# One kernel, three edits in its expert stage: query statistics between two sums, a normalisation on ScalarE, expert numbers folded in halves

## The chip, the cores and the metric

The program runs on 1 core of one Trainium2 chip. The metric is the time of one execution of the whole program on the device, in microseconds (us), lower is better. Before the change three runs took 5042.84, 5046.30 and 5049.78 us; the median is 5046.3 us.

## The reference, cut to what matters

The model is a convolution and attention layer over a 2 x 512 x 32 x 32 image, then an attention layer and a product-key expert layer over its 2048 tokens of 512 channels. The change touches the expert layer alone:

```python
def _L1_ffn_ref(hidden_states, Wq, bq, ln_g, ln_b, keys0, keys1, expert_down, expert_up):
    B, S, D, O = (1, 2048, 512, 512)
    H, QD, K, PK = (8, 256, 16, 256)
    q = (hidden_states @ Wq.T + bq).reshape(b, s, H, QD)
    mu = jnp.mean(q, axis=-1, keepdims=True)
    var = jnp.mean((q - mu) ** 2, axis=-1, keepdims=True)
    q = (q - mu) / jnp.sqrt(var + 1e-05) * ln_g + ln_b
    q0, q1 = (q[..., :HALF], q[..., HALF:])
    s0 = jnp.einsum('bshq,eq->bshe', _l2norm(q0), _l2norm(keys0))
    s1 = jnp.einsum('bshq,eq->bshe', _l2norm(q1), _l2norm(keys1))
    sc0, ix0 = jax.lax.top_k(s0, K)
    sc1, ix1 = jax.lax.top_k(s1, K)
    cs = (sc0[..., :, None] + sc1[..., None, :]).reshape(b, s, H, K * K)
    ci = (ix0[..., :, None] + ix1[..., None, :]).reshape(b, s, H, K * K)
    fs, pos = jax.lax.top_k(cs, K)
    fi = jnp.take_along_axis(ci, pos, axis=-1)
    w = jax.nn.softmax(fs, axis=-1)
    inner = jnp.einsum('bsd,bshkd->bshk', hidden_states, expert_down[fi])
    act = jax.nn.gelu(inner, approximate=False)
    return jnp.einsum('bshk,bshko->bso', act * w, expert_up[fi])
# called as: t = t + _L1_ffn_ref(_ln_t(t), ...), with _ln_t a layer normalisation over the 512 channels
```

A token's query is normalised per head, compared with two lists of 256 keys, the best 16 of each list are paired, the best 16 pairs are kept, and the sum of a pair's two key numbers is the number of the expert. An expert number is at most 510, so 512 experts are in play.

## The kernel before, in words

The program is one long hand-ordered sequence for each engine, tied together by semaphores; on an engine instructions run in the order written, and a wait holds everything behind it. The expert stage is the last one and starts some 3780 us into the span. It works on 16 tiles of 128 tokens, tile by tile in "turns" that are software-pipelined: in turn i the engines choose the experts of tile i, prepare the queries of tile i+1 and finish the expert sums of tile i-1.

One turn, engine by engine (names are functions of the kernel):

- **PE (TensorE)**, `turn` at L1961: `inner(i)`, the products of the tile with all 512 down-rows (32 matmuls, L1958); `hidden(i+1)`, four transposes of the normalised next tile HX (L1884); `queries(i+1)`, 40 matmuls of 512 columns into PSUM banks 0 to 3 (L1892, L1894); `experts(i-1)`, 128 matmuls of 12 columns in eight groups of 16 (L1939), which spread each token's weights over the 512 experts; `outputs(i-1)` (L1948, L1950), which waits for the amounts; `scores(i+1)` (L1900, L1907, L1911); `picks(i)`, four transposes (L1921, L1922) that wait for the weights of tile i. In `experts` the seventh group waits until the first sum has been read, since it writes the same PSUM bank again (L1935), and the sixth to eighth wait for one-hots from ScalarE (L1927).
- **DVE (VectorE)**, `turn` at L1429: `normalise(i+1)`, which writes HX (L1348); `weights_and_one_hots(i-1)` (L1403 to L1413), which waits for the picks; the first half of the best-16 search over the 16 score rows (L1370, L1375, L1379); `others` (L1438), given below; the second half of the search (L1370, L1375); the pairing and the best 16 pairs (L1465 to L1496); then the expert numbers: POS2 holds the place of each chosen pair, EQ compares the places with 0, 1, 2, ... in 16 bits (L1501; 20 candidates a pick for the first eight picks, 54 for the last eight, 64 picks each a row), EQ is multiplied by the candidates' key sums CI16 (L1507) and each row is summed to one number in FIF (L1510 over 64 x 20, L1511 over 64 x 54); from FIF come the high and low part of the expert number, then the weights, and the last instruction (L1519) releases `picks`.
- **ACT (ScalarE)**, `turn` at L987: `stage_row` copies the tile of turn i-1 to RT (L937); `hidden` copies the transposed HX out of PSUM (L920) once PE has made it; `one_hot` makes the one-hots of the last three groups (L976, L979); `gelu` (L985), which waits for the amounts; `normalise_queries` (L927), which waits for the query statistics' shifts; `write_out` (L934), `affine_and_squares` (L943, L946), `exponentials` (L950), the copies of the scores (L958, L963), `keep_numbers` (L968).

The order inside `others` of the kernel before:

```python
if not first:
    for d in range(3):
        sums(i - 1, d)
if not last:
    ins = query_stats(i + 1)
if not first:
    sums(i - 1, 3)
    amounts(i - 1)
```

`sums(i, d)` (L1420) waits for 32(d+1) of the 128 expert matmuls and reduces their bank; `query_stats` (L1386, L1389, L1391) waits for the last matmul of `queries`; `amounts` (L1427) needs all four sums. Behind them come the square roots (L1453, L172 to L178) and the shifts (L1394). Turn 0 has no sums, the last turn no query statistics.

`Steps` makes an instruction signal a semaphore and the engine wait for it, so `step(ins)` is the place where a result must be there before the next instruction starts; instructions without it may overlap a little. Everything in SBUF that is named here lies in one tensor, "arena" in the rows.

Of the kernel before, what the change touches and what calls it, by code (L numbers as in the profile page):

```python
# [21 lines left out]
ALU = mybir.AluOpType  # L22
ACT = mybir.ActivationFunctionType
AX_X = mybir.AxisListType.X
# [8 lines left out]
TILES = TOK // P  # L33
# [30 lines left out]
CAND, CAND1 = (sum(rows * cols for _, rows, cols in rectangles(n)) for n in (TOPK, FIRST))  # L64
# [116 lines left out]
def build(nc, A, out):  # L181
    ctx = ExitStack()
    with ctx:
        def sem(name):
            return ctx.enter_context(nc.semaphore(name))
# [24 lines left out]
        def at(off, n, dt=F32):  # L210
            x = ar[:, off:off + n]
            return x if dt == F32 else x.bitcast(dt)
# [47 lines left out]
        T = at(8192, 8192).rearrange("p (t c) -> p t c", t=TILES)  # L260
# [10 lines left out]
        MVA = at(44032, 32).rearrange("p (t a) -> p t a", a=2)  # L271
# [27 lines left out]
        EQ = [at(32768 + a, HEADS * FIRST * c // 2, F16).rearrange("p (n c) -> p n c", c=c) for a, c in ((0, CAND1), (640, CAND))]  # L299
# [9 lines left out]
        HX = at(40960, 512)  # L309
# [24 lines left out]
        GS = at(6624, 512).rearrange("p (t e) -> p t e", e=EL)  # L334
        IOTA16 = at(7136, 32, F16)
        FIF = at(7264, 128)
        ONES = at(7904, 128)

        def dram(name, shape, dt=F32):
# [122 lines left out]
        s_kt_mm = sem("kt_mm")  # L462
        s_kt_out = sem("kt_out")
        s_hx_ready = sem("hx_ready")
        s_ht_mm = sem("ht_mm")
        s_hs_done = sem("hs_done")
        s_in_mm = sem("in_mm")
# [224 lines left out]
        def _(act):  # L692
# [8 lines left out]
            for n in range(CC * NBLK):  # L701
                c, k = divmod(n, NBLK)
                i, h = 2 * c + k // 2, k % 2
# [6 lines left out]
                                 bias=v("dw_b")).then_inc(s_gel_done, 1)  # L710
# [21 lines left out]
            for g in range(2):  # L732
                h = slice(GD * g, GD * g + GD)
                nc.scalar.activation(KBD[h, :, h], ps[h, 6, :].rearrange("p (i j) -> p i j", i=IMG), ACT.Copy,
                                     scale=SCALE).then_inc(s_kv_ready, 1)
# [77 lines left out]
            with act.Fori(0, TILES // 2) as it:  # L813
                for k in range(2):
                    i = it * 2 + k
                    act.wait_ge(s_xt2_mm, i + 1 + 1)
                    for c in range(CC):
                        nc.scalar.activation(XNT[:, c, bass.ds(i * P, P)], ps[:, 2 + k, c * P:(c + 1) * P], ACT.Identity,
                                             bias=v("in_b")[:, c:c + 1], scale=v("in_g")[:, c:c + 1]).then_inc(s_xnt_done, 1)
# [65 lines left out]
            for u in range(UNITS):  # L885
                n = QT * u
# [30 lines left out]
            def hidden(t):  # L917

                act.wait_ge(s_ht_mm, t + 1)
                nc.scalar.copy(HS.rearrange("p k t -> p (k t)"), ps[:, 4, :]).then_inc(s_hs_done, 1)  # L920

            def normalise_queries(t, first=False):
                act.wait_ge(s_qs_ready, t + 1)
                if not first:
                    act.wait_ge(s_len_mm, t)
                for h in range(HEADS):
                    ins = nc.scalar.activation(QB[:, 2 * P * h:2 * P * (h + 1)], ps[:, h // 2, 2 * P * (h % 2):2 * P * (h % 2 + 1)], ACT.Identity,  # L927
                                               scale=sc[:, 96 + h:97 + h], bias=sc[:, 120 + h:121 + h])
                ins.then_inc(s_qa_done, 1)
# [56 lines left out]

            def turn(i, first=False, last=False):  # L987

                if not first:
                    stage_row(i - 1)  # L990
                if not last:
                    act.wait_ge(s_in_mm, i + 1)
                    hidden(i + 1)
                if not first:
                    one_hot(i - 1)
                gelu(i, first)
                if not last:
                    normalise_queries(i + 1)
                if not first:
                    write_out(i - 1)  # L1000
                if not last:
                    affine_and_squares(i + 1)
                exponentials(i)
                if not last:
                    scores(i + 1)
                keep_numbers(i)

            hidden(0)
            act.wait_ge(s_kt_mm, 1)
            nc.scalar.copy(KT.rearrange("p a e -> p (a e)"), ps[:, 7, :]).then_inc(s_kt_out, 1)  # L1010
# [13 lines left out]
        def _(dve):  # L1024
            step = Steps(dve, s_dve_step)
# [20 lines left out]
            t = [T18[:, s, :] for s in range(3)]  # L1046
# [9 lines left out]
            for tap in range(TAPS * TAPS):  # L1056
                y, x = divmod(tap, TAPS)
                first = y * PAD_COLS + x
# [36 lines left out]
            for part in range(3):  # L1095
                for a in range(2):
                    src = D2.rearrange("p (i a x) -> p i a x", i=IMG, a=2)[:, :, a, :]
                    ins = nc.vector.tensor_copy(FS[:, 3 * a + part, :, :], src)
# [4 lines left out]
                if part < 2:  # L1103
                    for a in range(2):
                        src = D2.rearrange("p (i a x) -> p i a x", i=IMG, a=2)[:, :, a, :]
                        ins = nc.vector.tensor_tensor(src, src, FS[:, 3 * a + part, :, :], ALU.subtract)
# [68 lines left out]
            with dve.Fori(0, NBLK) as k:  # L1175
                for o in range(CC):
                    dve.wait_ge(s_op_mm, k * CC + (o + 1))
                    x = X[:, o, bass.ds(k * BLK, BLK)]
                    nc.vector.scalar_tensor_tensor(x, ps[:, o, :], v("out_b")[:, o:o + 1], x, ALU.add, ALU.add).then_inc(s_x1_done, 1)
            dve.wait_ge(s_x1_done, 16 + 1)  # L1180
            for c in range(CC):
                for k in range(NBLK):
                    ins = nc.vector.bn_stats(bnst[:, k, :], X[:, c, k * BLK:(k + 1) * BLK])
# [26 lines left out]
            for k in range(NBLK):  # L1210
# [5 lines left out]
                for o in range(CC):  # L1216
                    x = X[:, o, k * BLK:(k + 1) * BLK]
# [122 lines left out]
            rsqrt(nc, step, sc[:, 32:48], MV4[:, :, 1], EPS, sc[:, 0:16], sc[:, 16:32])  # L1340
            step(nc.vector.tensor_copy(MVA[:, :, 0], MV4[:, :, 0]))
            step(nc.vector.tensor_copy(MVA[:, :, 1], sc[:, 32:48]))
            def token_rows(i):
                return T[:, bass.ds(i, 1), :].rearrange("p a c -> p (a c)")

            def normalise(t):
                x = token_rows(t)
                nc.vector.tensor_scalar(HX, x, MVA[:, bass.ds(t, 1), 0], MVA[:, bass.ds(t, 1), 1], ALU.subtract, ALU.mult).then_inc(s_hx_ready, 1)  # L1348

            normalise(0)  # L1350

            dve.wait_ge(s_d_in, 128)
            step(nc.vector.tensor_tensor(KSQ, KRAW, KRAW, ALU.mult))
# [63 lines left out]
            def sums(i, d):  # L1417

                dve.wait_ge(s_g_mm, i * 4 + (d + 1))
                nc.vector.tensor_reduce(GS[:, 2 * TG * d:2 * TG * (d + 1), :], ps[:, SUM_BANKS[d], 0:2 * TG * 12].rearrange("p (t a e) -> p t e a", a=3, e=EL),  # L1420
                                        AX_X, ALU.add).then_inc(s_sum_done, 1)
# [6 lines left out]

            def turn(i, first=False, last=False):  # L1429

                if not last:
                    normalise(i + 1)
                if not first:
                    weights_and_one_hots(i - 1)
                dve.wait_ge(s_sc_out, i * 2 + 2)
# [1 line left out]

                def others():  # L1438
                    if not first:
                        for d in range(3):  # L1440
                            sums(i - 1, d)
                    if not last:
                        ins = query_stats(i + 1)
                    if not first:
                        sums(i - 1, 3)
                        amounts(i - 1)
                    if last:
                        dve.wait_ge(s_len_out, i + 1)
                        rsqrt(nc, step, sc[:, 104:120], sc[:, 48:64], 0.0, sc[:, 0:16], sc[:, 24:40])
                    else:  # L1450
                        step(ins)
                        dve.wait_ge(s_len_out, i + 1)
                        step(nc.vector.tensor_copy(sc[:, 104:120], sc[:, 48:64]))  # L1453
                        roots(nc, step, sc[:, 96:120], sc[:, 0:24], sc[:, 24:48])
                        shifts()
                    inverse_lengths()
# [48 lines left out]
                for n, cand in enumerate((CAND1, CAND)):  # L1505
                    eq = EQ[n].rearrange("p (h k) c -> p h k c", h=HEADS)
                    ins = nc.vector.tensor_tensor(eq, eq, CI16[n].unsqueeze(2).broadcast_to([P, HEADS, FIRST, cand]), ALU.mult)  # L1507
                step(ins)
                fif = FIF.rearrange("p (a n) -> p a n", a=2)
                nc.vector.tensor_reduce(fif[:, 0], EQ[0], AX_X, ALU.add)  # L1510
                step(nc.vector.tensor_reduce(fif[:, 1], EQ[1], AX_X, ALU.add))  # L1511
                step(nc.vector.tensor_scalar(PICK[:, 1, :], FIF, 1.0 / EL, 0.5 / EL - 0.5, ALU.mult, ALU.add))
                step(nc.vector.tensor_scalar(PICK[:, 1, :], PICK[:, 1, :], ROUND, -ROUND, ALU.add, ALU.add))
                step(nc.vector.scalar_tensor_tensor(PICK[:, 2, :], PICK[:, 1, :], -float(EL), FIF, ALU.mult, ALU.add))
# [541 lines left out]
```

## Time and profile before

| | |
|---|---|
| median of three runs | 5046.3 us |
| the profiled execution's own time | 5045.76 us |
| its span, first to last instruction | 5043.7 us |
| mean granted TensorE clock, share of 2.4 GHz | 0.897 |
| busy over the whole span | PE 85%, DVE 73%, ACT 53%, POOL 11% |
| chain that ended last, whole span | PE 74%, DVE 18%, ACT 3%, issue 3%, DMA 1% |

The 40 slices of the page are 126 us each; a digit is the busy share in tenths. The expert stage is the last ten digits of each line:

```
PE   3999999999999999999579967789856777777773
DVE  7788888888888888888442240434376999999997
ACT  1677777777777777777211122233312544554453
PEclk7999999999999999999789987889877787778786
```

Idle times in the rows are those of the engine ahead of an instruction, with what ended them ("<-PE psum L1939" means that a matmul of line 1939 did); "issue" is time in which the engine waited for nothing that the profile shows.

### The profile page before, as it was taken

Reading aid. Unit: us, or ns where it says so; the run is one execution under the profiler, and the core shown is the slowest. Engines: PE = TensorE matmul, PEld = TensorE weight load, DVE = VectorE, ACT = ScalarE, POOL = GpSimd, SP = SyncE. Lnnn points to the kernel's source line nnn. Section 1 sums busy time; section 2 is a strip of 40 time slices with the busy share of each in tenths; the row PEclk is TensorE's granted clock in tenths of the full one; section 3 lists DMA queues with packets and bytes.
Section 4 is the critical chain, followed back from the end, with each engine's and each line's share of the span. In section 5 each row is a group of like instructions: output and inputs, shape, how many; then the busy total and the mean of one; then the engine's idle time right before and its main releaser. Section 6 shows DMA issues by size and latency. Waiting matters only on the chain.

```text
span 5043.7 us, 69926 instructions
## 1 busy us (share of the span) xinstructions
PE 4279.8 (85%) x22650; PEld 2596.1 (51%) x22656; DVE 3673.9 (73%) x7727; ACT 2654.4 (53%) x3976; POOL 563.1 (11%) x317
## 2 busy tenths in 40 slices
PE   3999999999999999999579967789856777777773
PEld 2555555555555555555248854445424555555553
DVE  7788888888888888888442240434376999999997
ACT  1677777777777777777211122233312544554453
POOL 1122222222222222221020000000010000000000
PEclk7999999999999999999789987889877787778786
DMA  1000000000000000000110000000100000000000
GB/s 42 2 3 2 3 2 3 3 2 3 2 3 3 2 3 2 3 3 2 51 58 1 1 9 0 24 13 13 53 14 6 5 2 4 4 2 4 4 4 5
DMA packets 39950, 45.63 MB, mean 9 GB/s; under 512 B 20152, under 2 KB 29371, under 8 KB 38591
## 3 DMA queue, kind: packets, MB, share of 16 engines
q1 hardware_dynamic: 39152, 43.90, 2.8%
q8 instruction: 50, 0.82, 0.1%
q10 hardware_dynamic: 720, 0.68, 0.0%
q14 instruction: 28, 0.23, 0.0%
HBM read 35.76 MB, written 8.80 MB: 9 GB/s over the span
## 4 chain that ended last, share of the span: by engine, by line
PE 74%; DVE 18%; ACT 3%; issue 3%; DMA 1%; DVEq 0%; SPq 0%; ACTq 0%; POOLq 0%; POOL 0%
PE psum L1613 12%; PE psum L1624 10%; PE psum L1615 9%; PE psum L1614 9%; PE psum L1894 4%; PE psum L1779 3%; PE psum L1599 3%; PE psum L1699 2%; PE psum L1700 2%; PE psum L1701 2%; DVE arena L1375 2%; DVE arena L1370 2%; PE psum L1812 2%; PE psum L1958 2%; PE psum L1939 2%
## 5 line engine op out<-in xcount | busy, mean ns | idle before, releaser
L1120 DVE SCALAR_TENSOR_TENSOR h_parts<-psum,h_parts 128x1024 fp32r<-128x1024 f32 x1024 | 1206.2, 1219 | 345.4 <-ACT h_parts L743 345.4
L743 ACT ACTIVATE h_parts<-psum 128x1024 fp32r<-128x1024 f32 x1024 | 994.9, 1024 | 556.5 <-PE psum L1599 556.5
L1613 PE MATMUL psum<-h_parts,w_parts 128*128 128x512 f32 x2044 | 900.2, 440 | 2.5 <-DVE h_parts L1120 2.5
L1615 PE MATMUL psum<-h_parts,w_parts 128*128 128x512 f32 x2044 | 808.5, 396 | 0.0
L1614 PE MATMUL psum<-h_parts,w_parts 128*128 128x512 f32 x2044 | 800.7, 392 | 0.0
L1127 DVE TENSOR_SCALAR arena<-psum,vec 128x512 f32<-128x512 f32 x1024 | 740.6, 751 | 2.7 <-PE psum L1615 1.2
L749 ACT ACTIVATE arena<-psum,vec 128x512 f32<-128x512 f32 x1024 | 698.9, 691 | 6.0 <-PE psum L1615 2.7
L1613 PEld LDWEIGHTS psum<-h_parts,w_parts 128*128 128x128 f32 x2044 | 382.1, 187 | 612.0 <-issue 450.7
L656 POOL TENSOR_TENSOR arena<-arena 128x1024 bf16<-128x1024 bf16 x256 | 487.8, 1906 | 1873.3 <-PE psum L1599 1207.0
L1624 PE MATMUL psum<-arena 128*32 128x512 f32 x4096 | 545.5, 605 | 0.9 <-ACT arena L749 0.9
L1615 PEld LDWEIGHTS psum<-h_parts,w_parts 128*128 128x128 f32 x2044 | 383.7, 188 | 90.1
L1614 PEld LDWEIGHTS psum<-h_parts,w_parts 128*128 128x128 f32 x2044 | 385.6, 189 | 43.2
L1911 PE MATMUL psum<-arena 128*128 128x256 f32 x512 | 168.4, 501 | 135.6 <-ACT arena L958 97.3
L1894 PE MATMUL psum<-arena 128*128 128x512 f32 x512 | 230.9, 594 | 0.0
L976 ACT ACTIVATE late<-arena 128x128 bf16<-128x128 f32 x768 | 229.1, 387 | 0.0
L1699 PE MATMUL psum<-h_parts,w_high_parts 128*128 128x512 f32 x512 | 202.6, 396 | 25.0 <-DVE h_parts L1197 24.7
L794 ACT ACTIVATE arena<-psum,vec 128x512 f32<-128x512 f32 x64 | 44.0, 687 | 326.0 <-PE psum L1701 326.0
L1911 PEld LDWEIGHTS psum<-arena 128*128 128x128 f32 x512 | 129.6, 259 | 166.8 <-ACT arena L958 98.6
L1599 PE MATMUL psum<-arena 32*128 32x512 bf16 x2048 | 202.2, 385 | 2.7 <-ACT arena L736 2.7
L1271 DVE TENSOR_REDUCE sc<-psum 128x1 f32<-128x256 f32 (+5 forms) x128 | 80.8, 673 | 167.4 <-PE psum L1812 167.4
L1375 DVE FIND_INDEX8 arena<-arena 128x8 uint32<-128x256 f32 x512 | 202.5, 419 | 0.0
L1700 PE MATMUL psum<-h_parts,w_high_parts 128*128 128x512 f32 x512 | 202.1, 395 | 0.0
(289 smaller groups left out, 5408.8 us busy)
## 6 DMA issues: line engine op xcount, KB each, us to landing
arena<-feature_parts SPq DMA_DIRECT2D x512, 2.2 KB
arena<-in_mlp_w SPq DMA_DIRECT2D x2, 4096.0 KB, 15.2
arena<-in_qkv_a SPq DMA_DIRECT2D x8, 768.0 KB, 4.3
arena<-in_x SPq DMA_DIRECT2D x4, 1024.0 KB, 9.9
position_bias<-arena SPq DMA_DIRECT2D x256, 16.0 KB
arena<-position_bias SPq DMA_DIRECT2D x8, 512.0 KB, 3.5
arena<-in_f_q_w SPq DMA_DIRECT2D x1, 4096.0 KB
out_x<-arena SPq DMA_DIRECT2D x16, 256.0 KB, 2.3
```

The lines of the kernel that those rows point to most:

```text
L656: nc.gpsimd.tensor_tensor(FM[:, block % 2], fx, fy, ALU.add).then_inc(s_fm_done, 1)
L743: nc.scalar.activation(h1[:, g % 2, 0, two, :], ps[:, two, :], ACT.Relu).then_inc(s_hi_done, 1)
L749: nc.scalar.activation(H2[g % 2][:, n, :], ps[:, bank(4 * g + n), :], ACT.Relu, bias=v("b1")).then_inc(s_h2_act, 1)
L1120: nc.vector.scalar_tensor_tensor(h1[:, g % 2, 1, two, :], ps[:, two, :], 0.0, h1[:, g % 2, 0, two, :].bitcast(F32), ALU.max, ALU.subtract) ...
L1127: nc.vector.tensor_scalar(H2[g % 2][:, n, :], ps[:, bank(4 * g + n), :], v("b1"), 0.0, ALU.add, ALU.max).then_inc(s_h2_dve, 1)
L1599: ins = mm(ps[:, k, :], WZ[r, :], FM[r, g // 2 % 2, 16 * (g % 2):16 * (g % 2) + 16, :], start=True, stop=True)
L1613: mm(z, w1p[:, 0, :], hi, start=True, stop=False)
L1614: mm(z, w1p[:, 0, :], lo, start=False, stop=False)
L1615: mm(z, w1p[:, 1, :], hi, start=False, stop=True).then_inc(s_z2_done, 1)
L1624: ins = mm(ps[32 * k:32 * k + 32, 7, :], SEL[:, g, :], H2[g % 2][:, k, :], start=(g == 0), stop=(g == GROUPS - 1))
L1699: mm(z, whi, xhi, start=start, stop=False)
L1894: ins = mm(ps[:, n, :], HS[:, c, :], WQ[:, c, n * BLK:(n + 1) * BLK], start=False, stop=(c == CC - 1))
```

## The change: what it does

1. The query statistics of the next tile are issued between the first and the second sum instead of between the third and the fourth.
2. The normalisation of the next tile (HX) is an ACTIVATE on ScalarE, `scale * x + bias`, at the head of ScalarE's turn, instead of a subtract-and-multiply on VectorE at the head of VectorE's. Its bias, minus mean times inverse deviation, is made once for all 16 tiles (SHIFT).
3. Ahead of the two sums over EQ, rows are folded in halves by 16-bit additions in place: 20 to 10 columns in one fold, 54 to 28 and then to 14 in two. The two sums then run over 64 x 10 and 64 x 14.

```diff
+        SHIFT = at(7168, TILES)
...
+            def normalise_row(t, first=False):
+
+                if not first:
+                    act.wait_ge(s_ht_mm, t)
+                nc.scalar.activation(HX, T[:, bass.ds(t, 1), :].rearrange("p a c -> p (a c)"), ACT.Identity,
+                                     scale=MVA[:, bass.ds(t, 1), 1], bias=SHIFT[:, bass.ds(t, 1)]).then_inc(s_hx_ready, 1)
...
             def turn(i, first=False, last=False):
 
+                if not last:
+                    normalise_row(i + 1)
                 if not first:
                     stage_row(i - 1)
...
+            act.wait_ge(s_shift_done, 1)
+            normalise_row(0, first=True)
             hidden(0)
...
-            def normalise(t):
-                x = token_rows(t)
-                nc.vector.tensor_scalar(HX, x, MVA[:, bass.ds(t, 1), 0], MVA[:, bass.ds(t, 1), 1], ALU.subtract, ALU.mult).then_inc(s_hx_ready, 1)
-
-            normalise(0)
+            nc.vector.scalar_tensor_tensor(SHIFT, MVA[:, :, 0], -1.0, MVA[:, :, 1], ALU.mult, ALU.mult).then_inc(s_shift_done, 1)
...
             def turn(i, first=False, last=False):
 
-                if not last:
-                    normalise(i + 1)
                 if not first:
                     weights_and_one_hots(i - 1)
...
                     if not first:
-                        for d in range(3):
-                            sums(i - 1, d)
+                        sums(i - 1, 0)
                     if not last:
                         ins = query_stats(i + 1)
                     if not first:
-                        sums(i - 1, 3)
+                        for d in range(1, 4):
+                            sums(i - 1, d)
                         amounts(i - 1)
...
+                folds = [[10], [28, 14]]
+                width = [CAND1, CAND]
+                for r in range(2):
+                    for n in range(2):
+                        if r < len(folds[n]):
+                            half, eq = folds[n][r], EQ[n]
+                            rest = width[n] - half
+                            ins = nc.vector.tensor_tensor(eq[:, :, 0:rest], eq[:, :, 0:rest], eq[:, :, half:half + rest], ALU.add)
+                            width[n] = half
+                    step(ins)
                 fif = FIF.rearrange("p (a n) -> p a n", a=2)
-                nc.vector.tensor_reduce(fif[:, 0], EQ[0], AX_X, ALU.add)
-                step(nc.vector.tensor_reduce(fif[:, 1], EQ[1], AX_X, ALU.add))
+                nc.vector.tensor_reduce(fif[:, 0], EQ[0][:, :, 0:width[0]], AX_X, ALU.add)
+                step(nc.vector.tensor_reduce(fif[:, 1], EQ[1][:, :, 0:width[1]], AX_X, ALU.add))
```

## Rows read from the trace of the kernel before

**Rows 1.** Windows, two turns: length, busy by engine, PEclk, DMA share, GB/s.

```profile
4347.13:4421.77 74.64, 52.30 (x328) 39.76 (x328) 70.03 (x271) 37.11 (x73) 0.00 (x0) 0.82 0.01 4
4421.77:4494.99 73.22, 54.17 (x328) 41.02 (x328) 70.03 (x271) 37.22 (x73) 0.00 (x0) 0.78 0.01 4
```

**Rows 2.** Groups by line, DVE, 3885 to 4935: busy, mean ns, idle before.

```profile
L1420 DVE TENSOR_REDUCE arena<-psum 128x128 f32<-128x384 f32 x56 | 31.2, 558 | 28.4 <-PE psum L1939 26.8
```

**Rows 3.** Timeline, DVE, the sums of one turn: start, duration, instruction, idle before.

```profile
4374.26 0.56 DVE L1420 TENSOR_REDUCE arena<-psum 128x128 f32<-128x384 f32 x1 [0.17 <-PE psum L1939]
4376.28 0.56 DVE L1420 TENSOR_REDUCE arena<-psum 128x128 f32<-128x384 f32 x1 [1.46 <-PE psum L1939]
4377.71 0.56 DVE L1420 TENSOR_REDUCE arena<-psum 128x128 f32<-128x384 f32 x1 [0.87 <-PE psum L1939]
4378.18 2.73 DVE L1386 BATCH_NORM_STATS2 bnst<-psum 128x6 f32<-128x256 f32 x8
...
4381.73 0.56 DVE L1420 TENSOR_REDUCE arena<-psum 128x128 f32<-128x384 f32 x1
4382.32 1.06 DVE L1427 TENSOR_TENSOR arena<-arena 128x512 f32<-128x512 f32 x1
4383.30 0.17 DVE L1453 COPY sc<-sc 128x16 f32<-128x16 f32 x1
```

**Rows 4.** Timeline, PE, the same turn from its picks to its outputs.

```profile
4345.97 0.90 PE L1921 MATMUL psum<-ident,arena 128*128 128x128 f32 x3 [5.18 <-DVE arena L1519]
4347.44 6.18 PE L1958 MATMUL psum<-arena 128*128 128x128 f32 x32 [0.35 <-ACT arena L968]
...
4372.08 6.45 PE L1939 MATMUL psum<-arena,late 128*128 128x12 bf16 x128
4383.44 0.79 PE L1948 MATMUL psum<-ident,arena 128*128 128x128 f32 x2 [4.91 <-DVE arena L1427]
```

**Rows 5.** Groups by line, DVE, 3885 to 5043: the number step and a 16-bit neighbour.

```profile
L1413 DVE TENSOR_TENSOR late<-arena 128x2048 bf16<-128x2048 bf16 x80 | 92.1, 1216 | 0.0
L1511 DVE TENSOR_REDUCE arena<-arena 128x64 f32<-128x3456 f16 x16 | 59.9, 3742 | 0.0
...
L1507 DVE TENSOR_TENSOR arena<-arena 128x3456 f16<-128x3456 f16 x16 | 31.2, 1950 | 0.0
...
L1510 DVE TENSOR_REDUCE arena<-arena 128x64 f32<-128x1280 f16 x16 | 23.8, 1486 | 0.5
...
L1507 DVE TENSOR_TENSOR arena<-arena 128x1280 f16<-128x1280 f16 x16 | 13.2, 824 | 0.6
```

**Rows 6.** Chain of waits, 4408 to 4422: start, us on the chain, what.

```profile
4410.96 2.70 DVE arena L1507 x2
...
4413.69 1.49 DVE arena L1510
...
4418.87 0.24 DVE arena L1512
```

**Rows 7.** Timeline, PE, the same turn: the second half of the scores, the picks.

```profile
4410.14 5.52 PE L1911 MATMUL psum<-arena 128*128 128x256 f32 x16 [8.49 <-ACT arena L958]
4420.62 0.90 PE L1921 MATMUL psum<-ident,arena 128*128 128x128 f32 x3 [4.96 <-DVE arena L1519]
```

**Rows 8.** Timeline, DVE, head of the next turn.

```profile
4421.09 0.55 DVE L1348 TENSOR_SCALAR arena<-arena 128x512 f32 x1 [0.53 <-issue]
4421.77 0.29 DVE L1403 CAST arena<-psum 128x128 bf16<-128x128 f32 x1
```

**Rows 9.** Timeline, ACT, head of the same turn.

```profile
4421.77 0.27 ACT L968 COPY arena<-psum 128x128 f32<-128x128 f32 x1 [4.21 <-PE psum L1922]
4422.19 0.62 ACT L937 COPY arena<-arena 128x512 f32 x1 [0.15 <-issue]
4427.33 0.58 ACT L920 COPY arena<-psum 128x512 f32<-128x512 f32 x1 [4.52 <-PE psum L1884]
```

**Rows 10.** Timeline, PE, start of the stage: transposes of tile 0, first query matmuls.

```profile
3780.04 1.12 PE L1884 MATMUL psum<-ident,arena 128*128 128x128 f32 x4 [56.68 <-DVE arena L1348]
3785.86 2.08 PE L1892 MATMUL psum<-arena 128*128 128x512 f32 x2 [4.71 <-DMA arena<-in_up]
```

More of the change, by code:

```diff
@@ L464, in build @@
         s_hx_ready = sem("hx_ready")
+        s_shift_done = sem("shift_done")
         s_ht_mm = sem("ht_mm")
@@ L1342, in _ @@
             step(nc.vector.tensor_copy(MVA[:, :, 1], sc[:, 32:48]))
-            def token_rows(i):
-                return T[:, bass.ds(i, 1), :].rearrange("p a c -> p (a c)")
-            def normalise(t):
-                x = token_rows(t)
-                nc.vector.tensor_scalar(HX, x, MVA[:, bass.ds(t, 1), 0], MVA[:, bass.ds(t, 1), 1], ALU.subtract, ALU.mult).then_inc(s_hx_ready, 1)
-            normalise(0)
+            nc.vector.scalar_tensor_tensor(SHIFT, MVA[:, :, 0], -1.0, MVA[:, :, 1], ALU.mult, ALU.mult).then_inc(s_shift_done, 1)
             dve.wait_ge(s_d_in, 128)
```

## The prediction, as it stood before the result

> **What bounds the kernel now.** The views were read from wide to close. The page's slices come first: in the last ten, the expert stage, DVE is the fullest engine, and all three edits lie there. The windows of two neighbouring turns come next: DVE is busy 70.03 us in both, while they last 74.64 and 73.22 us [rows 1]. PE is busy 52 to 54 us and ACT 37 us, so a turn is DVE's work plus what DVE waits for. The reader is to see that DVE's 70.03 us is the same in both and that the 1.42 us between them is waiting.
>
> Where it waits, the groups by line tell: over fourteen turns (3885 to 4935) the sums of L1420 are preceded by 26.8 us of idle time that ended with expert matmuls [rows 2], nearly 2 us a turn. The timeline of the sums in one turn splits it: 0.17 us ahead of the first sum, 1.46 ahead of the second, 0.87 ahead of the third, and then come the query statistics, which need none of the expert matmuls [rows 3]. At the end of a turn PE stands idle for the last instruction of DVE: 5.18 us ahead of the picks of one turn, 4.96 ahead of the next [rows 4, 7]. So the time of DVE there goes into the span one to one.
>
> **Part 1, the statistics between the first and the second sum.** Nothing is added and no DMA is moved; what is moved past the sums is sixteen statistics instructions and one addition. With the statistics behind the first sum, DVE works while the expert matmuls run on. In the turn shown the statistics start 0.47 us after the sum ahead of them (4377.71 to 4378.18) and hold DVE 3.55 us until the next sum (4381.73) [rows 3]. Put behind the first sum at 4374.26, they start at 4374.73, the second sum at 4378.28, the third and fourth at 0.59 us steps (4381.73 to 4382.32), the amounts at 4380.05 instead of 4382.32 [rows 3]. Gain 2.27 us, and 1.46 + 0.87 = 2.33 is the idle time that goes. The matmuls are ready: all 128 end by 4372.08 + 6.45 = 4378.53 [rows 4], and the fourth sum starts at 4379.46. What is late next is the first sum, which still waits for 32 matmuls. Its waits, read off the same timeline for the fourteen turns, are 1.0 us of the 26.8 (in four of them, 0.17 in the one shown), so **25.8 us** go. Turn 0 has no sums and the last turn no statistics; there the order stays.
>
> The seventh group of expert matmuls waits for the first sum, which does not move. The amounts come earlier, and with them the outputs of PE, for which it now stands idle 4.91 us [rows 4], and the gelu of ACT; both then wait for DVE as before.
>
> **Part 2, the normalisation on ScalarE.** It takes 0.55 us on DVE, from 4421.09 to 4421.64, and L1403 behind it starts at 4421.77 [rows 8]. ACT's copy, released by the same transposes, also starts at 4421.77 [rows 9]: L1403 starts when the picks are there, so DVE's instruction lies inside a wait and taking it away gives **0**, at most the 0.13 us between 4421.64 and 4421.77 in a turn, 2 us in all. On ACT it comes behind the copy of the numbers, which ends at 4422.04. The trace has no ACTIVATE of this form; the nearest row is the copy of an equal tile, 0.62 us [rows 9]. From below it can hardly cost less than that, from above I take twice it, 1.24, and for three addresses that depend on the turn the 0.53 us that DVE spends ahead of L1348 [rows 8]. HX is then ready by 4423.8 at the latest; PE, busy with the inner products, had its four transposes done only when ACT's L920 started at 4427.33 [rows 9], so about 2.9 us cover the step even if 0.6 us go off for the transposes. Behind it on ACT stand the row copy (0.62 us, needed only by the outputs) and then L920, for which ACT was idle 4.52 us: no shift. If the cover were gone, PE's inner products would be followed by a wait, and the queries, experts and first sum with it. For tile 0 the step is one small DVE instruction and one ACTIVATE ahead of a wait of 4.71 us for a DMA [rows 10]: 0.
>
> **Part 3, the folds.** Removed are sums over 1280 and 3456 elements, 1.486 and 3.742 us; their difference gives 2.256 us over 2176 elements, 1.037 ns an element and 0.159 us fixed [rows 5]. The new sums over 640 and 896 elements then take 0.823 and 1.088 us: 5.228 - 1.911 = 3.317 us saved. Added are three 16-bit additions, of 64 x 10 = 640, 64 x 26 = 1664 and 64 x 14 = 896 elements. Their nearest row is the 16-bit multiplication L1507: 0.824 and 1.950 us give 0.517 ns an element and 0.162 us fixed [rows 5]. So 0.493 + 1.023 + 0.626 = 2.142 us. From the chain, a pair of instructions with a step behind it takes a little less than its durations (2.73 against 2.774 for L1507, 4410.96 to 4413.69; 5.18 against 5.228 for the sums, to 4418.87) [rows 5, 6]; so the first pair of folds takes 1.47, the single fold with its step 0.65, the sums 1.86, together 3.98 instead of 5.18: 1.20 us a turn. All of it is behind the exponentials' release and ahead of the picks, for which PE waits. PE's own work there, the second half of the scores, ends at 4415.66, 4.96 us ahead of the picks [rows 7], so 1.2 us earlier is covered. It holds in all 16 turns, the last too: **19.2 us**.
>
> The folds read rows with gaps (26 of 54 columns, 14 of 54, 10 of 20), which L1507's output does not. Bounds: not faster than L1507's rate, since no two-input row here is; from above the rate of the sums, 1.037 ns an element, which makes the folds 0.82 + 1.88 + 1.09 = 3.79 us, so part 3 a loss of 0.45 us a turn. I take L1507's, as L1413, with still shorter runs (pairs of elements), has 1216 ns for 2048, the same rate [rows 5].
>
> A rule speaks against it here. L1507 has its second operand in rows of 108 bytes, so every other row starts on an odd word, and still takes 0.517 ns an element [rows 5]. The Trainium skill (Vector Engine (DVE) Microarchitecture Reference, Measured stream behaviour on trn2, the SBUF access granule) states, for 32-bit streams, that full rate wants runs of adjacent words that start on an 8-byte boundary, and gives 1.30 against 1.054 ns a column for pairs on an odd word; by it, as an estimate, the folds would stream 1.23 times as long, 0.39 us a turn, and the total would be about 5007 us. The row decides, and I take no such loss.
>
> **Sum.** 5045.8 (the profiled execution's own time, 0.5 below the median of the runs shown) - 25.8 - 0 - 19.2 = 5000.8; by the median 5001.3. I say 5001.
>
> **Rivals.** About 0.2%, 10 us, is what a measurement of this kernel can tell from no change.
>
> (a) The folds stream at the rate of the sums. For it: rows with gaps. Against it: L1413. 16 x 1.65 us is lost: 5001 + 26.4 = 5027. Chance 0.06; values between are more likely than the end.
>
> (b) The wait for the expert matmuls comes back at another place: PE is slower in the first 32, and DVE waits ahead of the first sum. For it: that wait is there already in four turns, so DVE and PE are near a tie; inner products take 6.18 us in the turn shown [rows 4]. Against it: PE gets no new work. If 1 us a turn comes back: 5001 + 14 = 5015. Chance 0.08.
>
> (c) Slower: the statistics now read PSUM while PE writes its last 96 expert matmuls into other banks, and the two hold each other up. Before, all but 0.35 us of the statistics ran after 4378.53 [rows 3, 4]. The fourth sum has 0.93 us of room (4378.53 to 4379.46); beyond it each microsecond is lost. To undo 45 us, 3.2 us a turn in fourteen turns, the 96 matmuls would have to end 4.1 us later; at 5 us later the time is 5046 + 14 x 0.9 = 5059. Against it: the sums take 558 ns on average [rows 2] whether matmuls run beside them or not. Chance 0.03.
>
> (d) The change doesn't do what it says, or only one half pays because PE or ACT becomes the bound of a turn: PE with 54 us of 73 busy [rows 1] is far from it. If all of part 3 were absorbed ahead of the picks: 5020. If nothing comes: 5046. Chances 0.03 and 0.02.
>
> **How the numbers follow.** My forecast, both gains within some 6 us, has 0.78. The likeliest time is 5001. Below it lie the 2 us of part 2 and the 1.0 us of waits at the first sum that might go too, and some 3 us of spread between executions (5042.8 to 5049.8 shown): 4995. Above it the page's odd rows, half of (b), and the same spread: 5014. Faster by over 0.2% in all of the forecast, (a), (b) and the first half of (d): 0.95; within 0.2%: 0.02; slower: 0.03.
>
> **What would show it.** In the changed profile the second to fourth sums should have no idle time ahead of them and the amounts should start 5.8 us after the first sum instead of 8.1; L1403 should stand behind idle time and start as far behind the picks as now (4420.62 to 4421.77, 1.15 us [rows 7, 8]); a fold of 1664 elements should take 1.02 us, the two sums 0.82 and 1.09; turns should be 71 to 72 us long. Wrong would be: a fold near 1.9 us, a wait of PE for HX (L1884), idle time ahead of the second or fourth sum, a wait of 1 us or more ahead of the first.

## The result and the profile after

The changed kernel takes 4993.4 us (median of four, 4992.0 to 4997.2) where the kernel before takes 5046.4 us beside it: ratio 0.9896, 95% interval 0.9879 to 0.9913, so 44 to 61 us less, 53 by the medians. The forecast was 5001 with a range from 4995 to 5014: faster, as forecast, and 1.6 us below the low end. The profiled execution took 4997.2 us, its span 4995.2, which is 48.5 less than the span before.

Windows of two neighbouring turns of the changed kernel (length, then busy time of PE, PEld, DVE, ACT, POOL, then PEclk, DMA share, GB/s), to be set beside [rows 1]:

```profile
4328.04:4398.48 70.44, 52.16 (x328) 39.71 (x328) 68.04 (x273) 37.81 (x74) 0.00 (x0) 0.81 0.01 4
4398.48:4469.36 70.88, 54.71 (x328) 41.59 (x328) 68.02 (x273) 37.91 (x74) 0.00 (x0) 0.80 0.01 4
```

DVE's work fell from 70.03 to 68.02 us a turn, and what it waits from 3.2 to 4.6 us down to 2.4 to 2.9. All fourteen turns are now 70.4 to 70.9 us long; before they lay between 73.2 and 74.7.

Groups by line, DVE, 3885 to 4890: the sums (L1426, before L1420) and the first copy of the turn (L1409, before L1403); busy, mean ns, idle before:

```profile
L1426 DVE TENSOR_REDUCE arena<-psum 128x128 f32<-128x384 f32 x56 | 28.6, 553 | 2.3 <-PE psum L1953 0.6
L1409 DVE CAST arena<-psum 128x128 bf16<-128x128 f32 x14 | 4.1, 292 | 13.9 <-PE psum L1936 13.9
```

The wait for the expert matmuls went from 26.8 us [rows 2] to 0.6. The timeline of the sums in one turn, beside [rows 3], shows the new order: one sum, the statistics, three sums in a row, the amounts.

```profile
4425.59 0.56 DVE L1426 TENSOR_REDUCE arena<-psum 128x128 f32<-128x384 f32 x1
4426.06 2.74 DVE L1392 BATCH_NORM_STATS2 bnst<-psum 128x6 f32<-128x256 f32 x8
...
4429.61 1.49 DVE L1426 TENSOR_REDUCE arena<-psum 128x128 f32<-128x384 f32 x3
4431.13 1.06 DVE L1433 TENSOR_TENSOR arena<-arena 128x512 f32<-128x512 f32 x1
4432.12 0.17 DVE L1457 COPY sc<-sc 128x16 f32<-128x16 f32 x1
```

The amounts start 5.54 us after the first sum (4425.59 to 4431.13); the forecast said 5.8. The difference is the three sums: without a wait between them they overlap a little and take 1.49 us, where the forecast put them 0.59 us apart. On PE, beside [rows 4], the 128 expert matmuls take what they took, and the idle time ahead of the outputs is 3.02 instead of 4.91 us:

```profile
4422.72 6.51 PE L1953 MATMUL psum<-arena,late 128*128 128x12 bf16 x128
4432.25 0.79 PE L1962 MATMUL psum<-ident,arena 128*128 128x128 f32 x2 [3.02 <-DVE arena L1433]
```

Groups by line and shape, DVE, 3885 to 5000: the three folds (L1520) and the two sums over EQ, beside [rows 5]:

```profile
L1525 DVE TENSOR_REDUCE arena<-arena 128x64 f32<-128x896 f16 x16 | 17.2, 1076 | 0.0
...
L1520 DVE TENSOR_TENSOR arena<-arena 128x1664 f16<-128x1664 f16 x16 | 16.3, 1020 | 0.0
...
L1524 DVE TENSOR_REDUCE arena<-arena 128x64 f32<-128x640 f16 x16 | 13.1, 820 | 0.6
...
L1520 DVE TENSOR_TENSOR arena<-arena 128x896 f16<-128x896 f16 x16 | 10.0, 626 | 0.5
...
L1520 DVE TENSOR_TENSOR arena<-arena 128x640 f16<-128x640 f16 x16 | 7.9, 492 | 0.6
```

In the order of these rows the forecast had 1.088, 1.023, 0.823, 0.626 and 0.493 us. The heads of two turns, timeline of all engines, beside [rows 8, 9]: L1533 is DVE's last instruction of a turn, L1935 the picks, L1409 DVE's first of the next.

```profile
4397.44 0.29 DVE L1533 TENSOR_TENSOR arena<-arena,sc 128x128 f32<-128x128 f32 x1
4397.79 0.55 PE L1935 MATMUL psum<-ident,arena 128*128 128x128 f32 x3 [3.56 <-DVE arena L1533]
4398.48 0.29 DVE L1409 CAST arena<-psum 128x128 bf16<-128x128 f32 x1 [0.75 <-PE psum L1936]
4399.11 0.81 ACT L928 ACTIVATE arena<-arena 128x512 f32 x1 [0.37 <-issue]
4404.10 0.60 PE L1898 MATMUL psum<-ident,arena 128*128 128x128 f32 x4
...
4467.87 0.29 DVE L1533 TENSOR_TENSOR arena<-arena,sc 128x128 f32<-128x128 f32 x1
4468.21 0.90 PE L1935 MATMUL psum<-ident,arena 128*128 128x128 f32 x3 [2.93 <-DVE arena L1533]
4469.36 0.29 DVE L1409 CAST arena<-psum 128x128 bf16<-128x128 f32 x1 [1.21 <-PE psum L1936]
```

Three transposes take 0.55 us in the one head, at a granted clock of 1.00 (2.4 GHz), and 0.90 us in the other, at 0.50 (1.2 GHz), so the head lasts 1.04 or 1.49 us. In the kernel before 2 of the 14 heads are shorter than 1.45 us, in this profile 8. HX is ready at 4399.11 + 0.81 = 4399.92, and PE takes it at 4404.10: 4.2 us of cover.

Where the time went, added over the fourteen turns by the starts of these instructions (before minus after):

| stretch of a turn | before, us | after, us | less | forecast |
|---|---|---|---|---|
| first copy to first sum | 380.05 | 379.82 | 0.2 | 0 |
| first sum to amounts | 106.05 | 77.62 | 28.4 | 25.8 |
| multiplication of EQ to the instruction behind its sums (7.91 and 6.70 us a turn) | 110.7 | 93.8 | 16.9 | 16.8 |
| last instruction to first copy of the next turn | 20.61 | 17.99 | 2.6 | 0, at most 2 |
| fourteen turns | 1037.97 | 989.83 | 48.1 | 42.6 |

### The profile page after: what moved, and what is told of

It reads as the page before. It is cut to its first block, busy times and chain, and to the rows that moved or that the text cites. A ratio compares the mean times of both kernels' runs of the same rounds, so it can differ in the third digit from the quotient of the medians.

```text
span 4995.2 us, 69981 instructions
## 1 busy us (share of the span) xinstructions
PE 4282.9 (86%) x22656; PEld 2596.7 (52%) x22656; DVE 3643.7 (73%) x7760; ACT 2666.4 (53%) x3992; POOL 562.5 (11%) x317
## 4 chain that ended last, share of the span: by engine, by line
PE 68%; DVE 24%; ACT 3%; issue 3%; DMA 1%; DVEq 0%; SPq 0%; ACTq 0%; POOLq 0%; POOL 0%
PE psum L1627 12%; PE psum L1638 10%; PE psum L1629 10%; PE psum L1628 9%; DVE arena L1381 4%; PE psum L1793 3%; PE psum L1613 3%; DVE arena L1376 3%; PE psum L1714 2%; PE psum L1713 2%; PE psum L1715 2%; PE psum L1826 2%; DVE arena L1385 2%; PE psum L1908 1%; DVE late L1419 1%
## 5 line engine op out<-in xcount | busy, mean ns | idle before, releaser
L1713 PE MATMUL psum<-h_parts,w_high_parts 128*128 128x512 f32 x512 | 202.6, 396 | 25.0 <-DVE h_parts L1210 24.7
```

## The experiments

Each expectation was written before its run. "Before" is the kernel before, timed on the same chip in the same series; the three series read 5042.9, 5045.5 and 5044.5 us for it (medians of 15, 9 and 15).

**The changed kernel again.** No edit.

> The changed kernel itself, once more. My theory: the gain is three terms of the expert stage (about 28 us from the statistics, 19 us from the folds, 0 to 3 us from the head of the turn), so 48 to 51 us less than the kernel before, 4995 to 4998 us where that reads 5046. Rival: there is a fourth term of some 4 us that the first profile does not show; then the difference is 53 us again and the stage or an earlier part is shorter in this profile than in the first.

Measured: 4991.6 us, ratio 0.9895 (0.9879 to 0.9910), 51 us less by the medians. Its profile has the same stage: from DVE's first key instruction to the end of the last amounts 1198.0 us, as in the first (1198.1); the kernel before has 1246.8. The three terms stand; whether there is a fourth is left to the last series.

**The statistics alone.** The kernel before with

```diff
-                        for d in range(3):
-                            sums(i - 1, d)
+                        sums(i - 1, 0)
...
-                        sums(i - 1, 3)
+                        for d in range(1, 4):
+                            sums(i - 1, d)
```

> The kernel before with the statistics between the first and second sum, nothing else. Theory: the idle time of 25.8 us ahead of the second and third sums goes, and two more sums in each of fourteen turns run back to back, 0.09 us less apiece, 2.6 us: 28 us less, 5018. Rival, the forecast's term alone: 25.8 us less, 5020.5. Rival, statistics and expert matmuls hold each other up: less than 15 us gained, with idle time ahead of the fourth sum.

Measured: 5009.1 us, ratio 0.9934 (0.9920 to 0.9947), 34 us less by the medians with an interval of 27 to 40. Groups by line, DVE, 3885 to 4900:

```profile
L1420 DVE TENSOR_REDUCE arena<-psum 128x128 f32<-128x384 f32 x56 | 28.6, 552 | 2.2 <-PE psum L1939 0.3
```

The wait is gone, and the stage is 1217.8 us long, 29.0 less: 28.5 of it between first sum and amounts (77.54 against 106.05). The time alone can't tell 28.5 from the forecast's 25.8, the trace does: the term was too small, by the sums in a row. No idle time came back ahead of the fourth sum: statistics and expert matmuls do not hold each other up (the matmuls take 6.42 to 6.53 us in either order).

**The folds alone.** The kernel before with the folds and the shorter sums of the diff above, nothing else.

> The kernel before with the folds, nothing else. Theory: 1.20 us a turn in 16 turns, 19 us less, 5027, and the wait ahead of the first sum unchanged. Rival: part of it is absorbed by the picks' wait for PE, under 10 us less.

Measured: 5018.2 us, ratio 0.9953 (0.9940 to 0.9967), 25 us less with an interval of 17 to 30; the stage is 25.1 us shorter, more than the term. Groups by line, DVE, 3885 to 4910:

```profile
L1420 DVE TENSOR_REDUCE arena<-psum 128x128 f32<-128x384 f32 x56 | 31.2, 558 | 24.6 <-PE psum L1949 22.9
```

The number step itself gives its 1.20 us a turn, but the wait ahead of the second and third sums fell too, from 26.8 to 22.9 us, and the heads by 2.3 us: the fourteen turns are 23.2 us shorter, 16.9 of it the folds' own. That extra is not to be had twice: with the statistics moved, the same wait goes anyway.

**The normalisation alone.** The kernel before with `normalise_row` on ACT in place of `normalise` on DVE.

> The kernel before with the normalisation on ScalarE, nothing else. Theory: the instruction lay inside the wait for the picks, which ends 1.50 us after the start of VectorE's last instruction in twelve of fourteen turns and earlier only in two: 0 to 1 us less, 5045 to 5047. Rival: the head of the turn is shorter whenever VectorE does not hold it, some 3 us less, 5043.

Measured: 5042.4 against 5042.9 us, ratio 0.9999 (0.9990 to 1.0008). The fourteen turns take 1037.99 us against 1037.97, the heads 20.55 against 20.61. By itself this part gives nothing.

**The normalisation undone.** The changed kernel with `normalise(i + 1)` back at the head of DVE's turn.

> The changed kernel with the normalisation back on VectorE (statistics moved and folds kept). Theory: VectorE's instruction then holds the head of the turn to 1.28 us or more after the start of its last instruction, where the changed kernel shows 1.04 to 1.5: some 2 us in fourteen turns come back, 2 us more than the changed kernel. Rival: nothing comes back, the head is set by the picks alone. Second rival: 0.55 us a turn come back, 8 us more.

Measured: 4989.1 us, ratio to the kernel before 0.9889 (0.9874 to 0.9904), not to be told from the changed kernel by the time. In the trace the fourteen heads take 19.34 us, against 17.99, 18.14 and 18.02 in the three profiles of the changed kernel. Timeline, DVE, a head of this kernel in which the picks are quick (L1405 is the first copy):

```profile
4392.05 0.29 DVE L1531 TENSOR_TENSOR arena<-arena,sc 128x128 f32<-128x128 f32 x1
4392.87 0.55 DVE L1350 TENSOR_SCALAR arena<-arena 128x512 f32 x1 [0.53 <-issue]
4393.34 0.28 DVE L1405 CAST arena<-psum 128x128 bf16<-128x128 f32 x1
```

The normalisation holds the copy at 1.29 us after L1531, where the picks would allow 1.04. So part 2 is worth 1.3 us, and only where the picks are quick, which is in 2 heads of the kernel before; the first theory holds, with a smaller number.

**The statistics undone.** The changed kernel with the old order of `others`.

> The changed kernel with the statistics back between the third and the fourth sum (folds and normalisation kept). Theory: the wait ahead of the second and third sums depends on TensorE's clock from the picks to the expert matmuls, and with the folds it is smaller than in the kernel before (1.9 to 2.2 us a turn between first sum and statistics less 0.93 us of work, in three turns of four), so 22 to 24 us more than the changed kernel, not 28; near 5016 where the kernel before reads 5043. Rival: parts simply add, 28 us more.

Measured: 5014.2 us, ratio 0.9938 (0.9924 to 0.9952). The fourteen turns take 1014.42 us, 24.6 more than with all three parts, not 28: first sum to amounts is 103.1 us. The theory's 22 to 24 was a little low, simple addition is out.

**Folds with needless work behind them.** The kernel with the folds alone, and behind its two sums

```diff
+                step(nc.vector.tensor_tensor(EQ[1][:, :, 24:54], EQ[1][:, :, 24:54], EQ[1][:, :, 24:54], ALU.max))
```

> The folds alone, with one needless 16-bit maximum over 64 x 30 elements behind the sums, 1.18 us, so that the number step takes as long as in the kernel before. Theory: what the folds alone gained beyond their own time (6 us over fourteen turns, ahead of the second and third sums) came from the moment at which the turn starts for TensorE's clock; with the old length the wait is the old one, 47 to 49 us between first sums and statistics over fourteen turns, and the stage is as long as before. Rival: the folds themselves shorten it; the wait stays at 43 us.

Measured in one execution: 5047.0 us against 5045.5. Groups by line, DVE, 3885 to 4935:

```profile
L1420 DVE TENSOR_REDUCE arena<-psum 128x128 f32<-128x384 f32 x56 | 31.2, 558 | 28.6 <-PE psum L1950 26.9
```

With the length of the old turn the old wait is back, 26.9 us, and the fourteen turns take 1037.89 us. So the 4 us of waiting that the folds saved came with the shorter turn, which moves the moment at which the next one starts, and not from the folds as such.

**Half of that work**, columns 28 to 40 in place of 24 to 54.

> The folds alone with half the needless work behind the sums, a maximum over 64 x 12 elements, 0.59 us. Theory: the wait ahead of the second and third sums follows the moment of the turn in TensorE's clock and not TensorE's idle time ahead of the picks in a simple way, so the sum of first sum to statistics over fourteen turns can lie anywhere from 36 to 50 us, and the turns with a long stretch from picks to expert matmuls (over 26 us) are those with the long wait. Rival: it goes with the idle time and lies half-way between 44.1 (no needless work) and 48.3 us (all of it), 46 us.

Measured in one execution: 5027.4 us. The wait is 27.0 us, the sum of first sum to statistics 47.75 us: not half-way, but at the full value. Timeline, PE, picks and expert matmuls of two neighbouring turns:

```profile
4629.48 0.55 PE L1932 MATMUL psum<-ident,arena 128*128 128x128 f32 x3 [4.33 <-DVE arena L1530]
4654.23 6.48 PE L1950 MATMUL psum<-arena,late 128*128 128x12 bf16 x128
4702.18 0.90 PE L1932 MATMUL psum<-ident,arena 128*128 128x128 f32 x3 [3.15 <-DVE arena L1530]
4728.31 6.47 PE L1950 MATMUL psum<-arena,late 128*128 128x12 bf16 x128
```

The turns alternate: 24.75 us from the picks to the expert matmuls behind 4.33 us of idle time, 26.13 us behind 3.15. The windows of these two stretches (columns as above; the number behind POOL's is the granted clock):

```profile
4629.48:4654.23 24.75, 23.64 (x81) 13.56 (x82) 24.04 (x80) 18.81 (x51) 0.00 (x0) 0.93 0.00 0
4702.18:4728.31 26.13, 25.02 (x80) 14.78 (x81) 25.28 (x85) 18.80 (x51) 0.00 (x0) 0.88 0.00 0
```

The long stretch is the one with the lower clock, 0.88 against 0.93, so TensorE spends some 3 us more of it at 1.2 GHz. All fourteen profiles on record show the same, with thirteen stretches each: 24.7 to 24.9 us where the mean clock is 0.93, 25.1 to 26.3 us where it lies between 0.91 and 0.87. In the kernel before and the three with folds but the old order of the sums, the wait ahead of the second sum is 0.06 to 0.55 us behind a short stretch and 0.95 to 1.47 us behind a long one, and there are 3 short ones in the kernel before, 10 with the folds alone, 3 with all of the needless work. With half of it there are 6, but the seven others all take 26.1 us or more, and the wait is the old one. So the waiting that the folds alone saved goes with TensorE's clock. It does not follow the idle time ahead of the picks: in the kernel before 4.97 us of it stand ahead of a stretch of 26.30 us and 4.96 us ahead of one of 24.69. What decides in which turns the clock is low for longer, these runs do not settle.

**A filled wait.** After the change DVE waits 13.9 us at the heads. The changed kernel with three of the next sixteen maxima put there:

```diff
-                if not first:
-                    weights_and_one_hots(i - 1)
                 dve.wait_ge(s_sc_out, i * 2 + 2)
                 step(nc.vector.tensor_copy(sc[:, 92:93], v("one")))
+                for j in range(3):
+                    nc.vector.max(VI[:, j // 2, 0, TOPK * (j % 2):TOPK * (j % 2) + 8], SC[:, j, :])
+                if not first:
+                    weights_and_one_hots(i - 1)
...
-                    for j in range(n):
+                    for j in range(0 if k else 3, n):
```

> The changed kernel with the first three of the sixteen maxima of the next search, and the short copy ahead of them, moved to the head of the turn, into VectorE's wait for the picks. Theory: the wait is 0.75 to 1.21 us there and the scores have arrived by then; 3 x 0.33 + 0.18 us of work go into it, so 0.7 to 1.2 us a turn in fourteen or fifteen turns, 10 to 17 us less than the changed kernel. Rival: VectorE is then later at the first sum's wait only in appearance, and TensorE, which does not get faster, is waited for there: under 4 us less, with idle time ahead of the first sum.

Measured: 4988.1 us, ratio 0.9884 (0.9869 to 0.9899). The fourteen turns are 4.0 us shorter than the changed kernel's, not 10 to 17. Groups by line, DVE, 3885 to 4885:

```profile
L1427 DVE TENSOR_REDUCE arena<-psum 128x128 f32<-128x384 f32 x56 | 28.6, 552 | 7.7 <-PE psum L1956 6.7
```

The first sum waits for expert matmuls again, 6.7 us where it was 0.6, and the heads grew from 18 to 25 us as three maxima and the copy are longer than the wait. The rival was nearer, though 4.0 us is just above its bound.

**Two maxima** in place of three.

> As the kernel with three early maxima, with two of them. Theory: three with the short copy take 1.18 us and lengthen the head of the turn from 1.04 to 1.50 to 1.82 us; two take 0.85 us and fit, so the head stays at 1.5 us, the first sum is reached 0.85 us earlier, and where TensorE is late (8 of 14 turns with three maxima) the wait there is what is left: 4 to 6 us less than the changed kernel in the stage, about what three give. Rival: twice that, 8 to 12 us less.

Measured: 4985.0 us, ratio 0.9880 (0.9865 to 0.9895), beside 0.9895 (0.9880 to 0.9910) for the changed kernel in the same series: the lowest time of all, but the intervals overlap. The trace has the fourteen turns 3.6 us shorter than the changed kernel's and a wait of 6.5 us for expert matmuls; the stage is 1194.0 us long, 4.1 less, as the theory has it. PE is the next bound in the turns in which it takes up to 26.3 us from picks to expert matmuls.

**The kernel before again.** No edit.

> The kernel before itself, for a second profile and more times. Theory: its expert stage, from the first key instruction of VectorE to the last amounts, is as long as in the first profile within 2 us (1246.8 us), and what differs between executions lies ahead of the stage, whose start was between 3780.7 and 3787.8 us in the profiles so far. Rival: the stage itself varies by 5 us or more from execution to execution.

Measured: 5042.7 us, ratio 0.9998 (0.9989 to 1.0007). The stage is 1246.8 us long, to the tenth what it was, and began at 3779.1 where the first profile had 3785.8. Executions of the same kernel differ by up to 13 us in this series (5035.8 to 5048.9); in these two profiles what differs lies ahead of the stage.

**The changed kernel a third time.** No edit.

> The changed kernel a third time, beside the kernel before on the same chip. Theory: the stage is 1198 us long again, 48.7 us less than before, and the times differ from those of the kernel before by 45 to 55 us. Rival: a fourth term outside the stage; then the difference of the times stays at 52 us or more with a narrower spread, and the start of the stage comes earlier than in the second profile of the kernel before by some 3 us.

Measured: 4991.2 us, ratio 0.9895 (0.9880 to 0.9910). The fourteen turns take 989.95 us as ever, but the stage only 1192.3 us, 6 less than in the other two profiles: neither theory had that. The difference is ahead of the turns. Timeline, PE, scores of tile 0 in the first profile of the changed kernel:

```profile
3824.20 6.27 PE L1925 MATMUL psum<-arena 128*128 128x256 f32 x16 [2.39 <-ACT arena L952]
3830.31 4.55 PE L1921 MATMUL psum<-arena 128*128 128x1 f32 x32
```

The window around them in the same profile, columns as above:

```profile
3824.00:3841.00 17.00, 16.80 (x67) 14.54 (x68) 0.00 (x0) 4.22 (x5) 0.00 (x0) 0.64 0.00 0
```

The same stretch of PE's timeline in the third profile:

```profile
3822.56 3.72 PE L1925 MATMUL psum<-arena 128*128 128x256 f32 x16 [2.39 <-ACT arena L952]
3826.12 3.63 PE L1921 MATMUL psum<-arena 128*128 128x1 f32 x32
```

And its window:

```profile
3822.00:3837.00 15.00, 14.44 (x99) 13.61 (x100) 1.72 (x6) 7.03 (x6) 0.00 (x0) 1.00 0.00 0
```

The granted clock was 0.64 there in the one and 1.00, the full 2.4 GHz, in the other, after the same work and the same idle time. From the start of the stage to the first copy of turn 1 it is 111.7 us here and 117.5 in the first profile, 5.9 less, and the stage is 5.7 us shorter. In the 12 us from the first score matmul on, the clock was 1.00 in this profile alone; it was 0.86 in the folds with half of the needless work (114.2 us to the first copy) and 0.64 to 0.70 in the other twelve (115.4 to 118.9 us).

## Why the prediction missed its range

**What bounds the kernel** was right. DVE's work and what DVE waits for made the turn, and what was taken off came off the time.

**Part 1** had the right mechanism and a term that was too small: 28.4 us measured, 25.8 forecast. The term counted only the idle time that goes. A sum behind a wait starts when the one ahead of it has ended, 0.56 us after that one's start; without the wait it starts some 0.47 us after it (three sums of 553 ns take 1.49 us). Two sums a turn gain these 0.09 us, 2.5 us over fourteen turns. The matmuls were ready as worked out.

**Part 2** was forecast at 0, at most 2 us, and the heads of the turns gave 2.6. Undoing it costs 1.3 us over fourteen turns, and doing it alone gives 0. The reason given, that the instruction lies inside the wait for the picks, holds for slow picks. Where the transposes run at the higher clock (0.55 us for three), the instruction would have held the head at 1.28 us. Quick heads are more frequent after the change (7 or 8 of 14 below 1.45 us in its three profiles, 2 before). That is the other 1.3 us: with the normalisation back on VectorE the heads still take 19.34 us against 20.61 before. The prediction had no term for it. The ACTIVATE took 0.81 us, between the 0.62 and 1.24 taken as bounds, and 4.2 us cover it.

**Part 3** was right in its steps: the three folds, the two sums and the 1.20 us a turn came within about 0.01 us. Rival (a) is out: a fold of 1664 elements takes 1.020 us with rows that have gaps. The estimate made with the rule of the Trainium skill (Vector Engine (DVE) Microarchitecture Reference, Measured stream behaviour on trn2, the SBUF access granule), 23% more for rows on an odd word, isn't borne out by these 16-bit rows: 0.516 ns an element between the folds of 640 and 1664, as for L1507 (0.517).

**The sum** is the step that failed, by two of its terms: 25.8 us for the statistics, where 28.4 came, and 0, at most 2, for the heads, where 2.6 came. With both, the fourteen turns are 48.1 us shorter and not 42.6. Outside them the miss went the other way: the folds of turn 0 and of the last turn were to give 2.4 us, and the stage has 0.6, as in the first two profiles turn 0 took 0.8 us longer to the first copy of turn 1 than before. So the stage's 48.7 us against 45.0 forecast is nearer than its terms were, by luck. The parts are not independent either: alone the folds shorten the fourteen turns by 23.2 us and the statistics by 29.7, the normalisation by 0; together it is 48.1, not 52.9, as the folds alone take some 4 us (26.8 to 22.9) of a wait that the statistics take whole. As the forecast gave the folds their own time alone, its sum counted nothing twice.

**The range** left no room for this. Its low end stood 6 us below the forecast, for part 2, the first sum's waits and the spread of executions together, where executions of one kernel alone spread over 7 us before and over 13 later. What carried the median past it is in part open: the stage's 48.7 us from 5046.4 would be 4997.7, inside the range, and the median is 4 us lower. In the result and in the two later series with this kernel the medians differ by 53, 51 and 53 us. The third profile, with its quick turn 0, has a stage 54.5 us shorter, and the two profiles without it are the slowest of their four executions; so quick turns 0 in the other executions may be the rest, but executions without a profile show no stage, and this is not shown.

**The rivals**: (b) did not come, the wait ahead of the first sum fell from 1.0 to 0.6 us. (c) did not come, as the statistics alone show. (d) did not come, as the statistics alone and the folds alone show.

**The signs**: the second to fourth sums have no idle time ahead of them, and the folds and sums took the times given. The turns last 70.4 to 70.9 us and not 71 to 72, the amounts start 5.54 us after the first sum and not 5.8, and the first copy starts 1.15 us behind the picks in slow heads only, 0.69 in quick ones; these are the two terms again.

## What to carry to other kernels

Work that needs nothing from a neighbour is best put where the engine would wait for that neighbour, and the gain is the idle time, plus what the delayed instructions save when they run in a row. An instruction taken out of a wait gives nothing until something else shortens that wait. And a range for a sum of small terms needs the spread of single executions beside the terms: here the executions of an unchanged kernel lay up to 13 us apart, more than the terms were off.

## What was not expected of the hardware

The granted clock of TensorE differed between executions of the same kernel at the same place, 0.64 and 1.00 in the scores of tile 0, with 2.39 us of idle time ahead of the matmuls in both, and the stretch up to the first copy of turn 1 was 5.9 us longer in the slower one. And the length of a turn on VectorE moved its wait for TensorE: the folds alone cut it from 26.8 to 22.9 us, 0.59 us of needless work behind them put it at 27.0, and 1.18 us at 26.9. The wait went with the granted clock from the picks to the expert matmuls: 10 of 13 such stretches were at 0.93 with the folds alone, 3 before.
